# An attention slot cut into eight equal units, with its scores moved by half a slot and its normalisations on other engines

## The chip, the cores and the metric

The kernel runs on one core of a Trainium2 chip. The metric is the device time of one execution in microseconds (us), the median of the runs shown. Engine names: PE is TensorE (PEld its weight loads), DVE is VectorE, ACT is ScalarE, POOL is GpSimd, SP is SyncE, which here only issues DMAs.

## The reference, cut to what matters

Two layers, each with cross attention (16 heads of 8 columns) and an expert feed-forward part, on x of 32 batches x 128 tokens x 128 columns. The change touches the attention alone.

```python
x = x + tanh(g_xattn[0]) * L0_xattn(layernorm(x), ctx, ctx, Wq, bq, Wk, bk, Wv, bv, Wo, bo)
x = x + tanh(g_ffn[0]) * L0_ffn(layernorm(x), Wg, W1, W2)
x = x + tanh(g_xattn[1]) * L1_xattn(layernorm(x), ctx, Wq, Wkv)      # no biases, no Wo
x = x + tanh(g_ffn[1]) * L1_ffn(layernorm(x), gate_w, w1, b1, w2, b2)

# L0_xattn
Q, K, V = (query @ Wq.T + bq, key @ Wk.T + bk, value @ Wv.T + bv)    # each (B, 16, 128, 8)
out = softmax(Q @ K.T / sqrt(8)) @ V
return out @ Wo.T + bo
```

## The kernel before, in words

**Pairs and slots.** A layer's attention handles its 32 batches in 16 pairs. Each engine has its own program, written out slot by slot by `pair_slots` (slot numbers p = -4 to 17), and in one slot the engines work on pairs at different stages: n (four ahead: statistics of x), f (three ahead: normalised x and context are transposed, Q and K computed and split into a high and a low 16-bit part), r (two ahead: V, and Q and K read back from a scratch in DRAM in another layout), m (one ahead: maxima of the scores), a (the pair itself: scores, exponentials, first half of the value products), b (one behind: second half of the value products, output, new x and its statistics) and z (two behind: normalised new x, routing logits). Semaphores alone tie the engines; within an engine the order is the program's.

**Within a slot.** A pair has 8 steps i, one for each of 2 batches c and 4 groups g of 4 heads. `scores_for_maxima(i)` (four matmuls, L537) fills one of two banks MB, and DVE reduces it (`maxima(i)`, L750); step i waits until step i-2 of the other engine is read. `scores(i)` (one matmul of 512 columns, L524) fills one of two banks ST, and ACT takes its exponential into PT (L422); it too waits for step i-2. The maxima enter the scores as two further rows of the product: PE transposes MX, DVE splits it in two halves MH (L805, L807), and SP copies both into rows 96 and 97 of QS (`QS_N<-MH`, L308). `scores(0)` of a pair waits for that copy.

**Around the steps.** `values` (L627, 16 products, each of which fills 32 partitions of one of four column tiles, one head per column tile), `keep_av` (ACT copies the result to OT), `out_t` (four transposes back), `normalized` (DVE: reciprocal L832 and product L833) are done twice a pair, once for each batch. Then in layer 0 transposes of OK, a copy OKT and the product with Wo (L594), and on DVE `X = gate * PA + X` (L793) and the bias (L795). DVE also does both normalisations (L730, to XN and XN_N), the statistics (L721, L722, L725), the low part of Q and K (L813, L817) and the copy of V to VA with its bias (L770, L772). POOL turns variances into 1/sqrt (L364, L365: RSTD, RSTD_N) and copies XN_N to N (L370). SP issues, in this order in a slot: context CX (L279), reads of Q and K for r (L288, L289), three writes of the high parts for f (L295), the two copies of MH for m (L308), two writes of the low parts for f. In layer 0, two loads of 1040 KB of padding are issued ahead of slot 0 (`padding`, L273).

Of the kernel before, what the change touches and what calls it, by code (L numbers as in the profile page):

```python
# [11 lines left out]
ALU = mybir.AluOpType  # L12
# [62 lines left out]

class Chain:
# [35 lines left out]
def program(nc, at, x_in, ctx_in, gates_in, wsq_in, wg_in, vec_in, w0_in, w1_in, const_in,  # L112
# [7 lines left out]
    with ExitStack() as ctx:  # L120
# [3 lines left out]
        def sb(name, shape, dt=F32):  # L124
# [12 lines left out]
        VEC = sb("VEC", [P, 2 * D + 2])  # L137
# [16 lines left out]
        RSTD_N = sb("RSTD_N", [P, 2, 2])  # L154
        XN = sb("XN", [P, 2, 2 * D])
        XN_N = sb("XN_N", [P, 2, 2 * D])

# [9 lines left out]
        OT = sb("OT", [P, 2, 4 * P])  # L167
        RC = sb("RC", [P, 2, H])
# [40 lines left out]
         av_done, av_kept, o_t, o_kept, ok_t, ok_kept, wo_done, x_new, n_stats, n_rstd, n_norm, n_copied, n_t,  # L209
# [6 lines left out]
            shift0 shift1 s_banks exp_done av_done av_kept o_t o_kept ok_t ok_kept wo_done x_new n_stats n_rstd  # L216
            n_norm n_copied n_t n_kept lg_done lg_kept dve_own pool_own act_own set_dve set_act set_pool
# [23 lines left out]
        def pair_slots(layer, slot, begun=None):  # L241

            for p in range(-4, PAIRS + 2):
                if begun and p == 0:
                    begun()
                slot(lambda d: Pair(layer, (p + d) // 4, (p + d) % 4) if 0 <= p + d < PAIRS else None)  # L250

        def tile_slots(layer, slot):

            n = TILES[layer]
            for i in range(-2, n + 1):
                slot(lambda d: Tile(layer, i + d) if 0 <= i + d < n else None)

# [4 lines left out]
        def _(sp):  # L262
# [12 lines left out]
            def attention_slot(pair):  # L275
                if a := pair(4):
                    sp.wait_ge(front_t, before(a.g - 1))
                    settle(sp)
                    sp.dma_start(CX[:, a.u, :].rearrange("p (c d) -> p c d", c=2),  # L279
                                 ctx_in[bass.ds(a.b, 2), :, :].rearrange("c p d -> p c d")).then_inc(CXS[a.u], 16)  # L280
                if r := pair(2):
# [3 lines left out]
                    settle(sp)  # L285
                    rows = spread[r.u].rearrange("g j s d n -> j (s d) g n")
                    for j in range(J):
                        sp.dma_start(QS[24 * j:24 * j + 24, r.r, j:H:J, :], rows[j, :, :, 0:256]).then_inc(SPREAD[r.u], 16)  # L288
                    sp.dma_start(KS[0:96, r.r, :, :], spread[r.u].rearrange("g j s d n -> (j s d) g n")[:, :, 256:512]  # L289
                                 ).then_inc(SPREAD[r.u], 16)  # L290
                if f := pair(3):
# [8 lines left out]
                    settle(sp)  # L300
# [3 lines left out]
                if a := pair(1):  # L304
                    sp.wait_ge(m_split, a.g + 1)
                    settle(sp)
                    for part in range(2):
                        sp.dma_start(QS[96 + part:97 + part, a.r, :, :].rearrange("o h (c q) -> o (h c) q", c=2),  # L308
                                     MH[:, a.u, part, :]).then_inc(SHF[a.u], 16)
                if f := pair(3):  # L310
                    sp.wait_ge(hl_done, f.g + 1)
                    settle(sp)
# [38 lines left out]
        def _(pool):  # L351
# [10 lines left out]
            def rstd(ve, mv, to, done):  # L362
                settle(pool)
                chain.link(nc.gpsimd.tensor_scalar(out=ve, in0=mv, scalar1=LN_EPS, scalar2=None, op0=ALU.add))  # L364
                nc.gpsimd.tensor_tensor(out=to, in0=ve, in1=EXPO[:, :], op=ALU.pow).then_inc(done, 1)  # L365

            def attention_slot(pair):
                if z := pair(-2):
                    pool.wait_ge(n_norm, z.g + 1)
                    nc.gpsimd.tensor_copy(N[:, bass.ds(z.b, 2), 0:D],  # L370
                                          XN_N[:, z.u, :].rearrange("p (c d) -> p c d", c=2)).then_inc(n_copied, 1)
                if n := pair(4):
                    pool.wait_ge(x_stats, n.g + 1)
                    pool.wait_ge(x_norm, before(n.g - 1))
                    rstd(VE[:, :], MV[:, n.u, :, 1], RSTD[:, n.u, :], x_rstd)
                if b := pair(-1):
                    pool.wait_ge(n_stats, b.g + 1)
                    pool.wait_ge(n_norm, before(b.g - 1))
                    rstd(VE_N[:, :], MV_N[:, b.u, :, 1], RSTD_N[:, b.u, :], n_rstd)
# [16 lines left out]
            for layer in range(2):  # L396
                pair_slots(layer, attention_slot)
                expert_layer(layer)
# [3 lines left out]
        def _(act):  # L402
# [9 lines left out]
            def attention_slot(layer):  # L412
                def slot(pair):
                    a, b, z, f = pair(0), pair(-1), pair(-2), pair(3)

                    def exponentials(i):
                        c, g = i // G, i % G
                        if a:
                            act.wait_ge(s_banks, 8 * a.g + i + 1)
                            if g == 0:  # L420
                                act.wait_ge(av_done, before(2 * a.g + c - 1))
# [3 lines left out]
                    if b:  # L425
                        keep_av(b, 1)
                    exponentials(0)
                    exponentials(1)
# [4 lines left out]
                    exponentials(2)  # L433
                    if b and layer == 0:
                        act.wait_ge(ok_t, b.g + 1)
                        act.wait_ge(wo_done, b.g)
                        nc.scalar.activation(OKT[:, :], PA[:, 0:256], ACT.Copy).then_inc(ok_kept, 1)
                    exponentials(3)
                    if z:
                        act.wait_ge(n_t, z.g + 1)  # L440
                        act.wait_ge(lg_done, z.g)
# [669 lines left out]
```

## Time and profile before

| what | value |
|---|---|
| median of 3 runs | 944.74 us (943.28 to 947.07) |
| the profiled execution: its own time, and its span | 948.92 us, 947.1 us |
| attention of layer 0: from the first maxima matmul to the last logits | 33.0 to 246.5 us |
| attention of layer 1: the same | 451.7 to 652.1 us |
| busy of the span: PE, DVE, ACT, POOL | 60%, 54%, 37%, 32% |
| costliest group on DVE: maxima, L750, x256 | 168.7 us |
| costliest group on ACT: exponentials, L422, x256 | 148.6 us |

The span is one execution from its first to its last instruction; the time beside it also has what lies around it. A row of a timeline gives start and duration in us, engine, line, operation, and in brackets the idle time before it and what ended it. A matmul's duration is modelled and reaches beyond the start of the next one, and so do a little those of the other engines: what an instruction takes of its engine is the distance from its start to the next one's.

### The profile page before, as it was taken

What the parts mean: (1) busy time and instruction counts of PE and PEld (TensorE: products, weight loads), DVE (VectorE), ACT (ScalarE), POOL (GpSimd) and SP (SyncE); (2) the same over time, 40 slices, a digit from 0 to 9 for tenths busy, and PEclk for the clock granted to TensorE, in tenths of its full rate; (3) what the DMA queues carried; (4) which work ended last, traced back from release to release, by engine and by line L of the source; (5) the groups of instructions that cost most, each with busy time, mean ns of one, the idle gap of its engine ahead of it and who ended that gap; (6) DMA issues with size and microseconds to landing.
All of it is one profiled execution on the core that took longest, in us unless ns stands there. A gap on an engine that the chain in (4) does not pass through costs nothing.

```text
span 947.1 us, 17441 instructions
## 1 busy us (share of the span) xinstructions
PE 566.8 (60%) x5649; PEld 442.1 (47%) x5649; DVE 513.7 (54%) x1617; ACT 348.0 (37%) x731; POOL 298.4 (32%) x390
## 2 busy tenths in 40 slices
PE   1688888988200038812678888983000199999910
PEld 1456666665100027611456666652000099999910
DVE  3568888886588003414688888875500034344314
ACT  1156666656000013301356666663000055555500
POOL 5011111111002737731012222111577535545520
PEclk9999999999555559965799999996555599999965
DMA  7352223320000313345323333210221222222254
GB/s 234 92 168 78 77 76 81 81 70 3 1 0 14 96 59 97 102 141 216 90 79 84 85 82 82 78 26 1 70 65 51 62 57 69 74 74 69 61 159 125
DMA packets 88313, 76.48 MB, mean 81 GB/s; under 512 B 13600, under 2 KB 80032, under 8 KB 87648
## 3 DMA queue, kind: packets, MB, share of 16 engines
q1 hardware_dynamic: 80112, 57.11, 22.0%
q0 software_dynamic: 7040, 14.53, 4.7%
q10 hardware_dynamic: 1072, 3.73, 1.2%
q8 instruction: 47, 0.77, 0.3%
q14 instruction: 42, 0.34, 0.1%
HBM read 45.60 MB, written 33.46 MB: 83 GB/s over the span
## 4 chain that ended last, share of the span: by engine, by line
PE 34%; DVE 22%; DMA 13%; POOL 12%; issue 9%; SPq 6%; ACT 2%; ACTq 0%; DVEq 0%; POOLq 0%
POOL dispatched L386 10%; PE bank L680 8%; PE bank L690 8%; DVE MX L750 7%; PE bank L510 5%; PE bank L627 5%; DMA QS_N<-MH 4%; SPq L295 3%; PE bank L537 3%; POOL returned L393 2%; DVE PT L956 2%; PE bank L524 2%; DMA QS_N<-returned 2%; DMA CX<-in_ctx 2%; DVE XN_N L730 1%
## 5 line engine op out<-in xcount | busy, mean ns | idle before, releaser
L750 DVE TENSOR_REDUCE MX<-bank 128x4 f32<-128x512 f32 x256 | 168.7, 682 | 53.6 <-PE bank L537 51.1
L422 ACT ACTIVATE PT<-bank 128x512 f32<-128x512 f32 x256 | 148.6, 599 | 60.9 <-PE bank L524 59.3
L393 POOL DMA_INDIRECT returned<-PT,META_ROW x124 | 118.9, 959 | 113.8 <-DVE PT L1047 90.0
L482 ACT ACTIVATE XGT<-bank 128x256 f32<-128x256 f32 x62 | 23.8, 384 | 261.6 <-PE bank L510 261.6
L510 PE MATMUL bank<-CONST,PT 128*128 128x128 f32 x124 | 26.1, 294 | 148.9 <-issue 142.1
L537 PE MATMUL bank<-KS,QS_N 96*128 96x128 f16 x1024 | 99.2, 228 | 24.6 <-DVE MX L750 12.3
L524 PE MATMUL bank<-QS_N,KS 98*128 98x512 f16 x256 | 99.1, 389 | 21.8 <-DMA QS_N<-MH 20.2
L690 PEld LDWEIGHTS bank<-WALL,HT 128*128 128x128 f32 x808 | 98.6, 192 | 10.4 <-issue 7.5
L690 PE MATMUL bank<-WALL,HT 128*128 x808 | 101.4, 276 | 3.3 <-ACT HT L487 2.3
L537 PEld LDWEIGHTS bank<-KS,QS_N 96*128 96x128 f16 x1024 | 72.8, 102 | 63.6 <-DVE MX L750 34.0
L680 PE MATMUL bank<-XGT,XT_HL_WR 128*128 128x256 f32 x404 | 100.7, 389 | 0.0
L386 POOL DMA_INDIRECT dispatched<-N,SLOT x64 | 62.1, 970 | 94.1 <-DVE EX L1018 75.2
L510 PEld LDWEIGHTS bank<-CONST,PT 128*128 128x128 f32 x124 | 15.5, 149 | 153.7 <-issue 143.4
L1035 DVE COPY META_ROW<-PT 128x2 int32<-128x2 int32 x62 | 11.1, 179 | 137.0 <-DMA PT<-dispatched 111.3
L680 PEld LDWEIGHTS bank<-XGT,XT_HL_WR 128*128 128x128 f32 x404 | 74.2, 196 | 7.8
L627 PE MATMUL bank<-PT,VA 128*32 128x128 f32 x2048 | 69.2, 275 | 5.9 <-DVE X L795 5.9
L493 ACT ACTIVATE HT<-bank,XT_HL_WR 128x256 f32<-128x256 f32 x156 | 64.0, 472 | 21.4 <-PE bank L680 21.4
L627 PEld LDWEIGHTS bank<-PT,VA 128*32 128x32 f32 x2048 | 52.4, 109 | 20.3 <-issue 13.5
L364 POOL TENSOR_SCALAR VE<-MV 128x2 f32<-128x2 f32 x32 | 7.0, 220 | 170.0 <-DVE MV L725 164.7
L467 ACT ACTIVATE OT<-bank 128x512 f32<-128x512 f32 x64 | 38.2, 598 | 60.0 <-PE bank L627 60.0
L1043 DVE TENSOR_TENSOR PT<-bank,WALL 128x256 f32<-128x256 f32 x39 | 16.6, 425 | 72.8 <-PE bank L690 66.9
L370 POOL COPY N<-XN_N 128x256 f32<-128x256 f32 x32 | 12.7, 398 | 125.0 <-DVE XN_N L730 125.0
(169 smaller groups left out, 918.2 us busy)
## 6 DMA issues: line engine op xcount, KB each, us to landing
spread<-XT_HL_WR SPq DMA_DIRECT2D x128, 64.0 KB, 2.1
PT<-dispatched SPq DMA_DIRECT2D x62, 130.0 KB
QS_N<-spread SPq DMA_DIRECT2D x128, 48.0 KB
KS<-spread SPq DMA_DIRECT2D x32, 192.0 KB
WALL<-in_w SPq DMA_DIRECT2D x1, 4624.0 KB, 20.2
CX<-in_ctx SPq DMA_DIRECT2D x32, 128.0 KB, 2.3
spread<-XT_HL_WR SPq DMA_DIRECT2D x32, 128.0 KB, 2.3
dispatched<-in_pads SPq DMA_DIRECT2D x2, 1040.0 KB, 7.8
```

Of the source, the lines that this page charges most:

```text
L386: pool.indirect_dma_start(xs[layer][:, :], bass.IndirectOffsetOnAxis(ap=SLOT[:, k, b:b + 1], axis=0), (N, N2)[k][:, b, :], None).then_inc( ...
L393: pool.indirect_dma_start(ys[layer][:, :], bass.IndirectOffsetOnAxis(ap=META_ROW[:, a.f, c:c + 1], axis=0), YS[:, a.f, c, :], None).then_i ...
L422: nc.scalar.activation(PT[:, c, 4 * g:4 * g + 4, :].rearrange("p j q -> p (j q)"), ST[i % 2][:, :], ACT.Exp, scale=SCALE[layer]).then_inc( ...
L467: nc.scalar.activation(OT[:, c, :], PA[:, :], ACT.Copy).then_inc(av_kept, 1)
L493: last = nc.scalar.activation(HT[:, a.u, m, :], bank[2 * a.u + m // 2][:, TILE * (m % 2):TILE * (m % 2) + TILE], ACT.Gelu, bias=WR[:, a.t, ...
L510: return nc.tensor.transpose(to, of, ident[0:n, 0:n])
L524: nc.tensor.matmul(ST[i % 2][:, :].rearrange("p (j q) -> p j q", j=J), KS[0:98, a.r, g, c * P:(c + 1) * P], QS[0:98, a.r, J * g:J * g + J, ...
L537: last = nc.tensor.matmul(MB[i % 2][:, j * P:(j + 1) * P], QS[0:96, m.r, J * g + j, c * P:(c + 1) * P], KS[0:96, m.r, g, c * P:(c + 1) * P ...
L627: last = nc.tensor.matmul(PA[32 * g:32 * g + 32, j * P:(j + 1) * P], VA[:, a.r, c, J * g + j, :], PT[:, c, J * g + j, :], start=True, stop ...
L680: last = nc.tensor.matmul(bank[2 * a.u + m // 2][:, TILE * (m % 2):TILE * (m % 2) + TILE], WR[:, a.t, m * P:(m + 1) * P], XGT[:, a.u, :], ...
L690: last = nc.tensor.matmul(bank[6 + a.u][:, c * D:(c + 1) * D], HT[:, a.u, m, c * P:(c + 1) * P], WALL[:, bass.ds(r + (W1COLS[layer] + m * ...
L750: V.tensor_reduce(out=MX[:, m.u, 2 * J * g + c:2 * J * (g + 1):2], in_=MB[i % 2][:, :].rearrange("p (j k) -> p j k", j=J), op=ALU.max, axi ...
```

## The change

- **The slot.** Eight units, each of them `scores_for_maxima(i)` and one `scores`, then one or two further tasks: in units 0 to 3 steps 4 to 7 of pair b, in units 4 to 7 steps 0 to 3 of pair a. So a pair's scores begin four units later than before in the slot, and end in the next slot. Slots run to p = 18, and there is one more stage, y (three behind), for the logits.
- **The maxima's way.** MX is transposed in unit 0 of the slot after its maxima, DVE splits it behind `maxima(0)`, and SP issues its copy first in the slot, ahead of the reads, CX and all writes. `scores(a, 0)` in unit 4 waits for it.
- **Two heads in a column tile.** `head(g, j)` gives a new order of heads (columns of Wq, Wk and the biases are permuted on the host). VA has each head's 8 columns in the first or the last 8 of a pattern of 64, so that two heads are accumulated in the same 32 partitions. Both batches then fill one bank; one copy to OT, one set of four transposes, one reciprocal (128x32) and one product (128x256) take the place of two each.
- **Biases.** The bias of V is multiplied by Wo once at the start and added to bo and the gate, as BIAS. POOL adds BIAS to X in layer 0, after it has normalised the pair.
- **Engines.** Both normalisations leave DVE: XN is made by POOL, N by ACT (scale RSTD_N and offset OFFSET_N, which POOL makes). The copy of V to VA goes to ACT. XN_N and its copy are gone; PE transposes N.
- `settle` calls in these loops are gone.

```diff
-            for p in range(-4, PAIRS + 2):
+            for p in range(-4, PAIRS + 3):
...
# SP
             def attention_slot(pair):
-                if a := pair(4):
-                    sp.wait_ge(front_t, before(a.g - 1))
-                    settle(sp)
-                    sp.dma_start(CX[:, a.u, :].rearrange("p (c d) -> p c d", c=2),
...
+                if a := pair(0):
+                    sp.wait_ge(m_split, a.g + 1)
+                    for part in range(2):
+                        sp.dma_start(QS[96 + part:97 + part, a.r, :, :].rearrange("o h (c q) -> o (h c) q", c=2),
+                                     MH[:, a.u, part, :]).then_inc(SHF[a.u], 16)
...
# POOL
+                    if n:
+                        pool.wait_ge(x_stats, n.g + 1)
...
+                        for c in range(2):
+                            last = nc.gpsimd.tensor_scalar(out=XN[:, n.u, c * D:(c + 1) * D], in0=batch(n, c),
+                                                           scalar1=MV[:, n.u, c, 0:1], scalar2=RSTD[:, n.u, c:c + 1],
+                                                           op0=ALU.subtract, op1=ALU.mult)
+                        last.then_inc(x_norm, 1)
+                        if layer == 0:
...
+                            nc.gpsimd.tensor_tensor(out=two(n), in0=two(n), in1=BIAS[:, :].unsqueeze(1).broadcast_to([P, 2, D]),
+                                                    op=ALU.add).then_inc(x_bias, 1)
+                    if z:
+                        pool.wait_ge(n_stats, z.g + 1)
...
+                        nc.gpsimd.tensor_tensor(out=OFFSET_N[:, z.u, :], in0=MINUS[:, :], in1=RSTD_N[:, z.u, :],
+                                                op=ALU.mult).then_inc(n_rstd, 1)
...
# ACT
+                    exponentials(a, 1)
+                    if b:
+                        act.wait_ge(av_done, 2 * b.g + 2)
+                        act.wait_ge(o_t, b.g)
+                        nc.scalar.activation(OT[:, :], PA[:, :], ACT.Copy).then_inc(av_kept, 1)
...
+                    exponentials(a, 3)
                     if z:
-                        act.wait_ge(lg_done, z.g + 1)
-                        nc.scalar.activation(LG[:, bass.ds(z.b * E, 2 * E)], PO[:, 384:384 + 2 * E], ACT.Copy).then_inc(lg_kept, 1)
-                    exponentials(7)
+                        act.wait_ge(n_rstd, z.g + 1)
+                        for c in range(2):
+                            last = nc.scalar.activation(N[:, z.b + c, 0:D], batch(z, c), ACT.Identity,
+                                                        scale=RSTD_N[:, z.u, c:c + 1], bias=OFFSET_N[:, z.u, c:c + 1])
+                        last.then_inc(n_copied, 1)
...
# PE
+                    scores_for_maxima(0)
+                    scores(b, 4)
+                    if a:
+                        pe.wait_ge(m_read, 8 * a.g + 8)
+                        pe.wait_ge(hl_done, r.g + 1 if r else PAIRS * (layer + 1))
+                        transpose(PG[0:32, 256:256 + P], MX[:, a.u, :]).then_inc(m_t, 1)
...
+                    scores_for_maxima(7)
+                    scores(a, 3)
+                    if z:
+                        pe.wait_ge(n_copied, z.g + 1)
...
+                            last = transpose(PF[:, 256 + c * P:256 + (c + 1) * P], N[:, z.b + c, 0:D])
...
                     for j in range(J):
                         for g in range(G):
-                            last = nc.tensor.matmul(PA[32 * g:32 * g + 32, j * P:(j + 1) * P], VA[:, a.r, c, J * g + j, :],
-                                                    PT[:, c, J * g + j, :], start=True, stop=True)
+                            last = nc.tensor.matmul(PA[32 * g:32 * g + 32, 256 * c + P * (j // 2):256 * c + P * (j // 2) + P],
+                                                    VA[:, b.r, c, head(g, j), :], PT[:, c, J * g + j, :],
+                                                    start=(j % 2 == 0), stop=(j % 2 == 1))
```

The units' further tasks on PE: 0, MX's transpose, `values(b, 0)`, in layer 0 the transposes of OK for z; 1, the transposes of XN and CX for f; 2, in layer 0 the product with Wo for z, and the logits of y; 3, Q and K of f; 4, `values(b, 1)`; 5, V of r; 6, the transposes of OT for b; 7, those of N for z.

PE in layer 0, the last steps of a steady slot and the first of the next, before (MX, OT, OK, XN_N are the sources of transposes, L524 is `scores`, L537 `scores_for_maxima`):

```order
L524 MATMUL bank<-QS_N,KS 128x512 [waits exp_done]
L510 MATMUL bank<-CONST,MX 32x128 [waits m_read]
L524 MATMUL bank<-QS_N,KS 128x512 [waits exp_done]
L627 MATMUL bank<-PT,VA 32x128 [waits av_kept,x_new,v_kept,exp_done]
L627 MATMUL bank<-PT,VA 32x128 x15
L613 MATMUL bank<-WG,NT 128x8 [waits n_kept]
L613 MATMUL bank<-WG,NT 128x8
L524 MATMUL bank<-QS_N,KS 128x512 [waits exp_done]
L510 MATMUL bank<-CONST,OT 128x128 [waits o_kept,av_kept,lg_kept]
```

The same place in the changed kernel (L564 is `scores`, L576 `scores_for_maxima`):

```order
L564 MATMUL bank<-QS_N,KS 128x512 [waits exp_done]
L550 MATMUL bank<-CONST,OT 128x128 [waits x_new,av_kept]
L550 MATMUL bank<-CONST,OT 128x128 x3
L576 MATMUL bank<-KS,QS_N 128x128 [waits m_read]
L576 MATMUL bank<-KS,QS_N 128x128 x3
L564 MATMUL bank<-QS_N,KS 128x512 [waits exp_done]
L550 MATMUL bank<-CONST,N 128x128 [waits front_kept,n_kept,v_kept,n_copied]
L550 MATMUL bank<-CONST,N 128x128
```

The transposes of OT and of N stand behind one `scores` each; those of XN_N stood in the middle of the slot.

ACT in layer 0, the end of a steady slot in the changed kernel (L442 is the exponential, L484 the copy to OT, L490 that of V, L497 the normalisation):

```order
L442 ACTIVATE PT<-bank 128x512 [waits s_banks]
L484 ACTIVATE OT<-bank 128x512 [waits o_t,av_done]
L442 ACTIVATE PT<-bank 128x512 [waits s_banks]
L490 ACTIVATE VA<-bank 128x16x2x8 [waits av_done,v_done]
L442 ACTIVATE PT<-bank 128x512 [waits s_banks]
L497 ACTIVATE N<-X,OFFSET_N,RSTD_N 128x128 [waits n_rstd]
L497 ACTIVATE N<-X,OFFSET_N,RSTD_N 128x128
```

L490 and L497 were work of DVE and POOL.

## Rows read from the trace of the kernel before

**Rows 1.** Busy time by stretch (start:end, length, busy by engine, PEclk, DMA share, GB/s)

```profile
33.01:59.02 26.01, 19.25 (x146) 13.85 (x150) 15.98 (x40) 7.70 (x15) 1.85 (x4) 1.00 0.56 163
59.02:204.75 145.73, 129.91 (x1646) 94.85 (x1642) 126.95 (x378) 90.15 (x190) 25.44 (x57) 1.00 0.29 77
204.75:226.14 21.39, 17.77 (x247) 12.39 (x239) 17.24 (x46) 12.23 (x26) 2.55 (x7) 1.00 0.12 31
226.14:246.50 20.36, 13.07 (x150) 8.87 (x150) 7.11 (x26) 8.69 (x20) 3.56 (x8) 0.87 0.01 2
451.69:475.46 23.77, 16.76 (x146) 12.40 (x150) 15.60 (x37) 8.72 (x14) 1.85 (x4) 0.76 0.32 83
475.46:614.61 139.15, 120.72 (x1574) 86.44 (x1570) 119.68 (x342) 85.79 (x166) 28.88 (x57) 1.00 0.31 81
614.61:634.33 19.72, 16.21 (x234) 11.09 (x226) 16.48 (x43) 11.66 (x24) 2.27 (x7) 1.00 0.15 37
634.33:652.10 17.77, 11.87 (x138) 7.66 (x138) 6.26 (x24) 8.23 (x18) 3.70 (x8) 0.87 0.01 1
```

**Rows 2.** Groups by line in 59.02:204.75 (busy us, mean ns | idle before)

```profile
L750 DVE TENSOR_REDUCE MX<-bank 128x4 f32<-128x512 f32 x96 | 63.4, 681 | 17.0 <-PE bank L537 15.9
L730 DVE TENSOR_SCALAR XN<-X,MV,RSTD 128x128 f32<-128x128 f32 x24 | 7.1, 339 | 0.0
L770 DVE TENSOR_TENSOR VA<-bank,VEC 128x128 f32<-128x128 f32 x24 | 5.7, 280 | 0.0
L795 DVE TENSOR_TENSOR X<-X,VEC 128x256 f32<-128x256 f32 x12 | 5.1, 424 | 0.4
```

**Rows 3.** Timeline of PE in one steady slot of layer 0

```profile
113.72 0.38 PE L524 MATMUL bank<-QS_N,KS 98*128 98x512 f16 x1
113.94 0.39 PE L537 MATMUL bank<-KS,QS_N 96*128 96x128 f16 x4
114.16 0.66 PE L594 MATMUL bank<-WSQ,OKT 128*128 128x128 f32 x4
114.66 0.60 PE L600 MATMUL bank<-XT_HL_WR,WSQ 128*128 128x256 f32 x2
...
115.53 0.38 PE L524 MATMUL bank<-QS_N,KS 98*128 98x512 f16 x1
115.81 0.28 PE L510 MATMUL bank<-CONST,MX 128*32 128x128 f32 x1
115.94 0.38 PE L524 MATMUL bank<-QS_N,KS 98*128 98x512 f16 x1
116.76 1.08 PE L627 MATMUL bank<-PT,VA 128*32 128x128 f32 x32 [0.44 <-DVE X L795]
117.77 0.61 PE L613 MATMUL bank<-WG,NT 128*128 128x8 f32 x4
```

**Rows 4.** Timeline of ACT in the same slot

```profile
110.66 0.60 ACT L422 ACTIVATE PT<-bank 128x512 f32<-128x512 f32 x1 [1.56 <-PE bank L524]
...
116.45 1.08 ACT L422 ACTIVATE PT<-bank 128x512 f32<-128x512 f32 x2
```

**Rows 5.** Timeline: the maxima's way to the scores, in slot 5 and in slot 15

```profile
104.73 0.28 DVE L807 SCALAR_TENSOR_TENSOR MH<-bank,MH 32x128 f16<-32x128 f32 x1
...
106.48 1.17 SPq L308 DMA_DIRECT2D QS_N<-MH  x2
...
110.23 0.39 PE L524 MATMUL bank<-QS_N,KS 98*128 98x512 f16 x1 [0.74 <-DMA QS_N<-MH]
...
224.32 0.28 DVE L807 SCALAR_TENSOR_TENSOR MH<-bank,MH 32x128 f16<-32x128 f32 x1
...
227.79 0.39 PE L524 MATMUL bank<-QS_N,KS 98*128 98x512 f16 x1
```

**Rows 6.** Timeline and group of POOL: copy, and 1/sqrt in either layer

```profile
112.17 0.40 POOL L370 COPY N<-XN_N 128x256 f32<-128x256 f32 x1 [4.37 <-DVE XN_N L730]
115.71 0.72 POOL L365 TENSOR_TENSOR RSTD<-VE,EXPO 128x2 f32<-128x2 f32 x1
600.17 1.02 POOL L365 TENSOR_TENSOR RSTD<-VE,EXPO 128x2 f32<-128x2 f32 x1
```

## What I predict, and from what

> **What bounds the kernel now.** I began with the busy shares, cut by stretch [rows 1]. The twelve steady slots of layer 0 take 145.73 us, 12.14 each, those of layer 1 139.15, 11.60 each, all at the full granted clock. DVE is busy 126.95 of 145.73 us and PE's modelled busy is 129.91: two engines near full, in a loop. The groups on DVE say where its idle time is [rows 2]: 15.9 of 17.0 us of waiting before the maxima are for PE, so DVE runs about 90% of the time and waits about 1 us a slot for the first maxima of the next pair. PE's timeline shows its side [rows 3]: the value products wait 0.44 us for DVE's new X, and the first scores wait 0.74 for the copy of the maxima [rows 5]. The loop is thus DVE with PE, and the copy beside it. DMA (29% of the engines) bounds nothing in these stretches. Before and after them are stretches of another kind: a start (26.0 and 23.8 us) and a run-out (20.4 and 17.8 us) in which every engine waits for the next step of one chain [rows 1].
>
> **What leaves DVE.** Two normalisations of two instructions each, V's copy and the bias [rows 2]. By start distance (the mean less 0.09) these are 4 x 0.25, 2 x 0.19 and 0.34: 1.7 us. Merging the two reciprocals and products saves about 0.4 (two start-ups of the four; bound 0 to 0.5). DVE falls from 11.1 to about 9.0 us a slot, of which the eight maxima are 4.8. It stops being the bound, so the question is what is late next: PE.
>
> **PE's new slot, layer 0.** Distances of starts [rows 3]: one scores 0.22, one group of four maxima matmuls 0.22, four matmuls of 128x128 0.50 (I take it for four transposes too, half for two), Q and K 0.87, MX 0.13, sixteen value products 1.01. The second set of four transposes is gone; nothing else is, since two heads in a column tile leave the number of products as it was. Units 0 to 7 then take 0.44 for the pair of steps plus: 0.13 + 1.01 + 0.25; 0.50; 1.00; 0.87; 1.01; 0.50; 0.50; 0.25. That is 3.52 + 6.02 = 9.5 us of PE.
>
> Now the waits, with t = 0 at the slot's first maxima matmul. An exponential begins 0.43 us behind its scores (110.23 to 110.66) and the next can begin 0.48 after it (two take 1.08, one 0.60) [rows 4]; a hand-over otherwise costs 0.05.
> - Unit 2: the second scores stand at 2.05, their exponential at 2.48 to 3.08, the OKT copy (0.39) ends at 3.35, so the product with Wo starts at 3.40 and not 3.21: 0.2 lost.
> - Unit 4: the scores of a could start at 5.93. The maxima's last reduction of the slot before is over, MX is transposed at 0.44, DVE does one reduction and the split (0.6) until 1.7. I come to the copy below.
> - Unit 6: the exponential of unit 5 runs 7.81 to 8.41, the OT copy behind it to 8.89, so the four transposes start at 8.94 instead of 8.54: 0.4 lost.
> - Unit 7: the last scores at 9.66, their exponential 10.09 to 10.69, and behind it on ACT the two normalisations of N. The trace has no such instruction; with a scale and offset from SBUF I bound one between 0.25 and 0.47 us and take 0.37, since 128 columns are half the OKT copy's 256. They end at 11.2, and PE, which has nothing but the transposes of N in its queue, starts them at 11.25 rather than 9.88. This is the change's own new wait: 1.4 us, with all the next pair's maxima queued behind it.
>
> The slot ends at 11.5 us. The same walk in layer 1, without OK's transposes and Wo, has Q and K wait for the XT copy until 4.30 (0.4 lost), scores of a at 5.39, OT's transposes at 8.40, N's at 10.7: 10.95 us. Gains 12 x 0.64 = 7.7 and 12 x 0.65 = 7.8 us.
>
> **The copy of the maxima.** Before, it takes from the split's end at 105.01 to the scores at 110.23, 5.2 us, 1.5 of it because SP was still issuing three writes; issue is 1.17 and landing 2.6. With nothing ahead in slot 15 it is 3.2 in all (224.60 to 227.79) [rows 5]. Now SP waits for it first, and the last writes ahead were issued in the slot before; queued behind SP's wait are the reads, CX and the writes, all of which have several us to spare. With 3.2 to 3.8 the copy is there at 4.9 to 5.5: hidden in layer 0 (5.93), at the edge in layer 1 (5.39). I take it as hidden; its cover is 1.0 and 0.5 us at best.
>
> **POOL.** Its copy of 256 columns is 0.40, a tiny instruction 0.22, a power 0.72 [rows 6]. Normalising XN: two of 0.3 (bound 0.3 to 0.6); the bias, two inputs, at least 0.4 and up to 0.8, taken 0.7. With statistics at 4.7, XN is done near 6.7 and BIAS near 7.4, the statistics of z come at 7.7 and OFFSET_N at 9.5; ACT asks at 10.6. So POOL is hidden with 1 us to spare. A 1/sqrt of 1.02 appears in layer 1 [rows 6] and would take a third of that.
>
> The profile does not price two-input work on POOL. The Trainium skill (GPSIMD Engine Reference, "Engine selection") speaks against this part of the change: elementwise work belongs to VectorE, and two-input operations are about twice as slow on GpSimd. Its figure of 4497 ns for 2048 columns would give some 0.6 us for the bias, an estimate from that page that would leave the sum as it is.
>
> **Start, run-out.** In the start, XN of the second pair no longer stands behind DVE's low part, and a pair's first slot no longer holds all eight scores behind a copy. In layer 0 the padding now lies ahead of that copy in SP's queue instead of behind it, yet all of it begins sooner. I take -4 us for each start (bounds -7 and 0). Slots 13 and 14 (21.39 and 19.72 us): shorter slots, but with less for PE ahead of unit 4, the copy is no longer hidden; -0.6 and +0.8. The run-out is where the change pays. Scores begun in unit 4 end a slot later, and the chain from the last exponentials through values, OT, output, Wo, X, statistics, POOL (now four instructions, 1.8 us, for 1.1), N, its transposes, NT and logits has nothing beside it. Slot 15 ends at 9.5; from there I count values(b, 1) at 4.9, output 8.1, Wo 9.1, X 9.8, statistics to 11.4, POOL to 13.2, N 13.9, logits 16.4: 25.9 for 20.36. In layer 1, 9.4 + 13.1 = 22.5 for 17.77. So +5.6 and +4.7.
>
> **The sum.** Layer 0: -4 - 7.7 - 0.6 + 5.6 = -6.7. Layer 1: -4 - 7.8 + 0.8 + 4.7 = -6.3. Together -13.0 us. The profiled execution took 948.92, so 935.9 for one like it; the median of the runs is 4.2 lower, 944.74, and gives 932. The one more matmul and DVE step at the start are priced at nothing (0 to 0.5): POOL and the loads are beside them. Routing and experts are unchanged.
>
> **Rivals.**
> - *The loop closes tighter* (0.13): DVE's and POOL's hand-overs cost less, transposes take 0.44, N 0.25, and the starts give -6 each. Slots of 11.1 and 10.6, hence another 9 + 4: about 919, down to 912. For it: I rounded PE's costs up. Against it: the wait for N is a true chain.
> - *POOL or ACT late* (0.15): bias and XN at their upper bounds and slow powers eat the 1 us, and OFFSET_N comes 0.3 to 0.6 late, straight into PE's wait for N. 24 slots x 0.3 to 0.6 is 7 to 14: 939 to 946.
> - *Slower: the copy is not hidden* (0.12). If the copy still takes its 5.2 us after the split, because writes of the slot before are in front of it in the queue, the scores of a start at 6.9: +1.0 in layer 0 and +1.5 in layer 1, 30 us in all: 962. It decides for slower when split to scores passes about 4.8 us, between the 3.8 I expect and the 5.2 measured [rows 5]. Against it: 1.5 of the 5.2 were SP's own, and are gone by the order.
> - *It does not decouple* (0.08): some hand-over that I don't see holds the slots at 12.1 and 11.6, and only start and run-out change, -8 + 10: 945 to 948.
>
> **How the numbers follow.** The forecast's case holds 0.52, 921 to 941. The range takes in all but the last rival but one and the edge of the first: 912 to 950. About 0.5% is what can be told from no change, below 940.0 or above 949.5: faster 0.50 + 0.13 + 0.05 = 0.68; same 0.02 + 0.10 + 0.08 = 0.20; slower 0.12.
>
> **What would show it.** The distance of the first maxima of successive slots: 11.5 and 10.95. DVE idle some 2.5 us a slot. PE's largest wait before the transposes of N, for ACT, about 1.4 us, and one of 0.4 before OT's. No wait of the scores for the copy in full slots, but one in slot 14. Run-outs of 26 and 22.5 us. Wrong would be: waits of ACT for POOL before N, waits of PE for the copy in every slot, or a run-out as short as before.

## The result, and the profile after

The changed kernel takes **964.57 us** in the median of ten runs (958.22 to 972.96), for 946.63 in ten runs of the kernel before on the same chip: a ratio of 1.018 (95% interval 1.015 to 1.021). It is slower, by about 2%; I had forecast 932 us, and 950 as the upper end.

The profiled execution took 964.72 us with a span of 962.6, 15.5 longer than before. First, as in [rows 1], busy time by stretch of the kernel after (start:end, length, busy by engine, PEclk, DMA share, GB/s): start, twelve slots, slots 13 and 14, run-out, of layer 0 and then of layer 1. PEclk is the granted clock of PE: 1.00 is 2.4 GHz all the time, 0.50 is 1.2 GHz all the time.

```profile
33.22:56.14 22.92, 14.51 (x98) 11.55 (x99) 13.49 (x31) 5.58 (x12) 6.51 (x10) 0.85 0.60 179
56.14:202.88 146.74, 125.63 (x1582) 94.41 (x1580) 106.55 (x267) 94.59 (x210) 50.53 (x99) 0.95 0.29 78
202.88:225.23 22.35, 16.73 (x242) 12.10 (x241) 14.96 (x34) 12.94 (x29) 2.69 (x8) 1.00 0.08 23
225.23:253.95 28.72, 17.81 (x191) 12.02 (x188) 5.78 (x21) 12.99 (x31) 4.04 (x12) 0.76 0.01 1
459.31:475.21 15.90, 12.89 (x99) 10.36 (x99) 13.02 (x28) 6.29 (x11) 5.06 (x8) 0.80 0.43 121
475.21:622.14 146.93, 122.24 (x1516) 89.77 (x1514) 103.20 (x256) 87.44 (x186) 42.84 (x88) 0.92 0.29 79
622.14:641.86 19.72, 15.16 (x230) 10.76 (x229) 14.88 (x34) 12.60 (x27) 2.69 (x8) 1.00 0.09 24
641.86:667.46 25.60, 16.83 (x173) 11.00 (x170) 5.69 (x21) 12.15 (x28) 4.04 (x12) 0.66 0.01 1
```

Against the same lines of [rows 1] the lengths changed so: start -3.1, twelve slots +1.0, slots 13 and 14 +1.0, run-out +8.4; in layer 1 -7.9, +7.8, 0.0, +7.8; the rest +0.5. DVE is relieved as planned (106.55 us busy for 126.95), and yet the twelve slots are not shorter. The third column from the end tells the other half: in [rows 1] PEclk was 1.00 in the twelve slots, now it is 0.95 and 0.92, and in the run-outs 0.76 and 0.66 for 0.87.

Next the timeline of PE (start, duration, operation, idle time before it and what ended it) in two slots of layer 0, at unit 7 and what follows it.

```profile
136.50 0.44 PE L550 MATMUL bank<-CONST,N 128*128 128x128 f32 x2 [1.45 <-ACT N L497]
136.78 0.39 PE L576 MATMUL bank<-KS,QS_N 96*128 96x128 f16 x4
137.00 0.38 PE L564 MATMUL bank<-QS_N,KS 98*128 98x512 f16 x1
137.22 0.27 PE L550 MATMUL bank<-CONST,MX 128*32 128x128 f32 x1
...
145.84 0.66 PE L550 MATMUL bank<-CONST,OT 128*128 128x128 f32 x4 [0.29 <-ACT OT L484]
...
148.39 0.69 PE L550 MATMUL bank<-CONST,N 128*128 128x128 f32 x2 [1.45 <-ACT N L497]
148.87 0.64 PE L576 MATMUL bank<-KS,QS_N 96*128 96x128 f16 x4
149.30 0.63 PE L564 MATMUL bank<-QS_N,KS 98*128 98x512 f16 x1
149.73 0.42 PE L550 MATMUL bank<-CONST,MX 128*32 128x128 f32 x1
```

The wait of 1.45 us is there, in every slot with an N to transpose, where and as long as I had put it. But behind that of 148.39 PE takes twice as long: from the start of the four maxima matmuls to that of the scores 0.43 us for 0.22, and the rows show 0.64 for 0.39 and 0.63 for 0.38. From 148.39 to 151.00 PEclk is 0.50: PE works at its lower level, 1.2 GHz, for a part of the slot. The distances of the maxima's transposes say what it costs: 11.88 or 11.89 us in five successive slots, then 12.51, 13.32, 13.24, 13.23, 13.31; in layer 1 the slots are 11.5 to 13.02.

ACT before that wait, and the groups of POOL in the twelve slots of layer 0 (busy us, mean ns | idle before):

```profile
135.09 0.60 ACT L442 ACTIVATE PT<-bank 128x512 f32<-128x512 f32 x1 [0.42 <-PE bank L564]
135.58 0.87 ACT L497 ACTIVATE N<-X,OFFSET_N,RSTD_N 128x128 f32<-128x128 f32 x2
```

```profile
L379 POOL TENSOR_SCALAR XN<-X,MV,RSTD 128x128 f32<-128x128 f32 x22 | 17.5, 800 | 1.2
L387 POOL TENSOR_TENSOR X<-X,BIAS 128x256 f32<-128x256 f32 x11 | 8.0, 725 | 0.9
L396 POOL TENSOR_TENSOR RSTD_N<-VE_N,EXPO 128x2 f32<-128x2 f32 x11 | 7.9, 718 | 0.9
```

The two normalisations of N take 0.87 us together behind the last exponential, and those of XN 0.80 each on POOL, beyond my upper bound of 0.6.

### The profile page after: what moved, and what is told of

It is laid out like the page before. It is cut to its first block, busy times and chain, and to the rows that moved or that the text cites. A ratio compares the mean times of both kernels' runs of the same rounds, so it can differ in the third digit from the quotient of the medians.

```text
span 962.6 us, 16878 instructions
## 1 busy us (share of the span) xinstructions
PE 563.3 (59%) x5523; PEld 447.7 (47%) x5523; DVE 465.5 (48%) x1363; ACT 360.2 (37%) x795; POOL 358.4 (37%) x502
## 3 DMA queue, kind: packets, MB, share of 16 engines
q0 software_dynamic: 7040, 14.53, 4.5%
## 4 chain that ended last, share of the span: by engine, by line
PE 45%; POOL 14%; issue 11%; DVE 10%; DMA 8%; ACT 7%; SPq 3%; ACTq 1%; DVEq 0%; POOLq 0%
POOL dispatched L406 9%; PE bank L684 8%; PE bank L731 8%; PE bank L550 7%; PE bank L741 7%; PE bank L576 5%; PE bank L564 5%; POOL returned L413 3%; ACT N L497 3%; DVE PT L968 2%; ACT OT L484 2%; PE bank L631 2%; DMA QS_N<-returned 2%; PE bank L632 1%; DMA QS_N<-MH 1%
## 5 line engine op out<-in xcount | busy, mean ns | idle before, releaser
L792 DVE TENSOR_REDUCE MX<-bank 128x4 f32<-128x512 f32 x256 | 174.4, 687 | 113.8 <-PE bank L576 113.4
L442 ACT ACTIVATE PT<-bank 128x512 f32<-128x512 f32 x256 | 152.4, 599 | 151.6 <-PE bank L564 151.3
L576 PE MATMUL bank<-KS,QS_N 96*128 96x128 f16 x1024 | 104.8, 229 | 16.1 <-DMA KS<-spread 12.9
L550 PE MATMUL bank<-CONST,PT 128*128 128x128 f32 x124 | 26.0, 294 | 148.1 <-issue 142.0
L564 PE MATMUL bank<-QS_N,KS 98*128 98x512 f16 x256 | 101.5, 401 | 8.5 <-DMA QS_N<-MH 8.2
L576 PEld LDWEIGHTS bank<-KS,QS_N 96*128 96x128 f16 x1024 | 79.3, 104 | 37.1 <-DMA KS<-spread 15.9
L550 PEld LDWEIGHTS bank<-CONST,PT 128*128 128x128 f32 x124 | 15.5, 149 | 152.8 <-issue 143.3
L684 PE MATMUL bank<-PT,VA 128*32 128x128 f32 x2048 | 81.0, 307 | 2.8 <-ACT LG L466 2.8
L1047 DVE COPY META_ROW<-PT 128x2 int32<-128x2 int32 x62 | 11.1, 178 | 145.2 <-DMA PT<-dispatched 111.2
L684 PEld LDWEIGHTS bank<-PT,VA 128*32 128x32 f32 x2048 | 60.3, 122 | 25.8 <-issue 18.9
L379 POOL TENSOR_SCALAR XN<-X,MV,RSTD 128x128 f32<-128x128 f32 x64 | 50.8, 801 | 3.4
L393 POOL TENSOR_SCALAR VE_N<-MV_N 128x2 f32<-128x2 f32 x32 | 7.3, 227 | 103.4 <-DVE MV_N L779 103.0
## 6 DMA issues: line engine op xcount, KB each, us to landing
WALL<-in_w SPq DMA_DIRECT2D x1, 4624.0 KB, 20.7
```

The lines of the kernel that those rows point to most:

```text
L379: last = nc.gpsimd.tensor_scalar(out=XN[:, n.u, c * D:(c + 1) * D], in0=batch(n, c), scalar1=MV[:, n.u, c, 0:1], scalar2=RSTD[:, n.u, c:c ...
L442: nc.scalar.activation(PT[:, c, 4 * g:4 * g + 4, :].rearrange("p j q -> p (j q)"), ST[i % 2][:, :], ACT.Exp, scale=SCALE[layer]).then_inc( ...
L550: return nc.tensor.transpose(to, of, ident[0:n, 0:n])
L564: nc.tensor.matmul(ST[i % 2][:, :].rearrange("p (j q) -> p j q", j=J), KS[0:98, x.r, g, c * P:(c + 1) * P], QS[0:98, x.r, J * g:J * g + J, ...
L576: last = nc.tensor.matmul(MB[i % 2][:, j * P:(j + 1) * P], QS[0:96, m.r, J * g + j, c * P:(c + 1) * P], KS[0:96, m.r, g, c * P:(c + 1) * P ...
L684: last = nc.tensor.matmul(PA[32 * g:32 * g + 32, 256 * c + P * (j // 2):256 * c + P * (j // 2) + P], VA[:, b.r, c, head(g, j), :], PT[:, c ...
```

## Experiments

I compare the runs by three lengths, read from the starts of the transposes of MX (one in each slot) on PE's timeline: the slots (the usual distance in each layer), the twelve distances from the second to the fourteenth, and the run-out from the last of them to the first reduction of the routing. For before, after and the main variants they are

| kernel | median us (before on its chip) | slot L0 / L1 | 12 slots L0 / L1 | run-out L0 / L1 |
|---|---|---|---|---|
| before | 946.63 | 12.11 / 11.53 | 148.3 / 139.1 | 23.2 / 20.1 |
| after | 964.57 (946.63) | 11.89 or 13.3 / 11.5 to 13.0 | 146.6 / 146.9 | 28.5 / 25.4 |
| e2_filled_wait | 949.56 (948.75) | 11.89 / 11.47 | 141.5 / 137.0 | 26.8 / 22.1 |
| e1_n_later | 912.01 (948.75) | 10.67 / 10.45 | 127.0 / 124.2 | 26.2 / 21.4 |
| e3_n_on_dve | 906.99 (948.75) | 10.76 / 10.02 | 128.9 / 120.0 | 26.9 / 20.8 |
| k1_padding_last | 957.18 (946.02) | 11.89 / 11.5 to 12.9 | 142.0 / 145.3 | 30.7 / 25.4 |
| k2_best_plain | 898.66 (946.02) | 10.78 / 10.01 | 128.3 / 120.0 | 24.5 / 22.2 |

**The wait filled.** My theory: the wait itself is known and paid for, and PE's standing still in it brings the clock down on top. The edit leaves the wait's end where it is, and keeps PE busy until then:

```diff
                     scores(a, 3)
+                    if a:
+                        if f: pe.wait_ge(hl_done, f.g + 1)
+                        for _ in range(6):
+                            nc.tensor.matmul(PG[...], KS[0:98, a.r, 3, 0:P], QS[0:98, a.r, 12:16, 0:P], ...)
                     if z:
                         pe.wait_ge(n_copied, z.g + 1)
```

> Edit: the changed kernel, with six matmuls of 512 columns added in unit 7 ahead of PE's wait for N; they read Q and K of the pair at hand and write a bank whose result nobody reads. They take about 1.3 us and stand where PE idles for 1.45, so the wait for N in time stays where it was and only PE's idleness goes. Theory (the granted clock falls because PE stands still there): every slot is 11.9 us in layer 0 and 11.5 in layer 1, the clock is full through both loops, the total falls by 13 to 14 us against the changed kernel, to 950 to 952. Rival (the clock falls for load or for another reason): slots of 13 us are there as before or more often, total 962 to 968.

PE's timeline of e2_filled_wait, in unit 7 of the first slot and of a steady one, and its busy time by stretch of the two loops:

```profile
56.25 2.57 PE L670 MATMUL bank<-QS_N,KS 98*128 98x512 f16 x6
...
128.53 0.44 PE L550 MATMUL bank<-CONST,N 128*128 128x128 f32 x2 [0.16 <-ACT N L497]
```

```profile
59.09:200.56 141.47, 134.71 (x1653) 97.09 (x1652) 106.67 (x267) 94.66 (x209) 50.51 (x99) 1.00 0.30 80
472.65:609.66 137.01, 126.68 (x1587) 89.45 (x1586) 103.42 (x255) 87.58 (x186) 42.82 (x88) 1.00 0.31 84
```

More work on PE, and the kernel is 15 us faster: 949.56 us, ratio 1.001 to before (0.999 to 1.004), for 1.018. PEclk is 1.00, all slots from the fourth on are alike, and the full-clock slot of after, 11.89 and 11.47, stands alone. The twelve distances fall by 5.1 and 9.9 us, and the run-outs, where some of the clock stays lower, by 1.8 and 3.3. The added matmuls also stand in the first slots of a layer, in which there is no N to wait for yet, and there they cost: in the first slot of layer 0 they run at the lower level and take 2.4 us (56.25 to 58.65) of the 2.7 by which this start is longer, and the second slot of each layer is 10.88 us for 9.86. So the lowered clock itself cost about 17 us in the two loops of after. The Trainium skill (TensorE: Matmul & The Clock Gate, "A second HAM failure mode: psum-queue depth-cycling") tells of a kernel in which PE idles briefly but often and its clock goes to and fro between the two levels; the trace of after agrees, with 0.29 and 1.45 us idle in slots of 11.89. The filling also raises the share of time in which PE is busy; no run tells this from the length of the single wait.

**The wait taken away, in two ways.** In e1_n_later the transposes of N move from unit 7 to unit 0 of the next slot, behind the value products and OK's transposes. In e3_n_on_dve one part of the change is undone: DVE normalises N, by the lines below, and ACT's lines for it are out.

```diff
                     maxima(6)
+                    if z:
+                        dve.wait_ge(n_rstd, z.g + 1)
+                        for c in range(2):
+                            last = V.tensor_scalar(out=N[:, z.b + c, 0:D], in0=batch(z, c), ...)
+                        last.then_inc(n_copied, 1)
                     maxima(7)
```

> Edit: the changed kernel, with PE's transposes of N moved from unit 7 to unit 0 of the next slot, behind the first eight value products and OK's transposes. Nothing else changes. Theory (PE's 1.45 us wait for ACT's N costs its own length in every slot, and makes the granted clock fall to the 1.2 GHz level in about half of the slots behind it): the slots come down to 10.5 to 10.8 us in layer 0 and 10.1 to 10.4 in layer 1, the clock is granted at its full level through both loops, and the total is 925 to 935. Rival A (the clock falls for another reason, the shorter work of PE in a slot): the wait goes, full-clock slots of about 10.6 alternate with ones above 12, and the total is 943 to 955. Rival B (another hand-over stands right behind the wait and takes its place): slots stay at 11.5 to 11.9 with the idle time elsewhere, total 945 to 962.

> Edit: one part of the change undone alone: N is normalised on DVE again, between its seventh and eighth maxima of the slot, instead of on ACT behind the last exponential. Theory (ACT's N behind the last exponential is the end of PE's longest wait): PE's wait for N falls from 1.45 us to under 0.5, DVE gains 0.5 us a slot and has it to spare, slots of 10.7 to 11.1 and 10.2 to 10.6 us, no lowered clock, total 928 to 938. Rival (DVE is still so near to bound that its 0.5 us shows, or that N waits for it): slots of 11.4 or more, total 945 or more.

Both gained more than I expected: ratios 0.962 (0.959 to 0.964) and 0.957 (0.954 to 0.960). I had left out of both expectations that the run-outs shorten too, and had not added up the terms with care: twelve slots of 1.1 and 1.5 us less, the clock, and some 6 us in the run-outs of e3. PE's timeline of e3_n_on_dve at the same place, with DVE and ACT:

```profile
129.87 0.60 DVE L834 TENSOR_SCALAR N<-X,MV_N,RSTD_N 128x128 f32<-128x128 f32 x2
...
130.23 0.60 ACT L442 ACTIVATE PT<-bank 128x512 f32<-128x512 f32 x1 [0.42 <-PE bank L558]
130.39 0.68 DVE L786 TENSOR_REDUCE MX<-bank 128x4 f32<-128x512 f32 x1
...
130.53 0.44 PE L544 MATMUL bank<-CONST,N 128*128 128x128 f32 x2 [0.33 <-DVE N L834]
```

The same work on DVE ends 0.33 us after PE asks, and needs no exponential to be over first. So what made the changed kernel slow was the place of N on ACT, behind the last exponential of the slot. The eight equal units with their lag then take 10.76 and 10.02 us for 12.11 and 11.53 before.

**Both ways at once.**

> Edit: the kernel with N on DVE (e3_n_on_dve) and PE's transposes of N in unit 0 of the next slot (e1_n_later) at once. Theory (each takes the same wait away, so they don't add): slots of 10.5 to 10.8 us and 9.9 to 10.1, total 904 to 908. Rival (what is left in the slot of e3_n_on_dve, 10.76 us for 10.67 of e1_n_later in layer 0, is PE's remaining wait for N): 10.4 or less in layer 0, total 898 to 903.

Together they do no better than either: 917.52 us, ratio 0.967 (0.963 to 0.972) for 0.962 and 0.957. The slot of layer 0, 11.18, is longer than both (10.67 and 10.76), that of layer 1, 10.48, is as in e1. Neither theory had this. PE's timeline at the start of a slot, and DVE's before it:

```profile
120.58 0.60 DVE L834 TENSOR_SCALAR N<-X,MV_N,RSTD_N 128x128 f32<-128x128 f32 x2 [0.20 <-POOL OFFSET_N L397]
...
121.10 0.69 DVE L786 TENSOR_REDUCE MX<-bank 128x4 f32<-128x512 f32 x1
...
121.84 0.29 PE L544 MATMUL bank<-CONST,MX 128*32 128x128 f32 x1 [0.64 <-DVE MX L786]
```

With nothing to wait for in unit 7, PE comes sooner to the transpose of MX, and that needs DVE's eighth maxima, which now stand behind N, and N behind POOL's OFFSET_N. By these rows a wait that was parallel to another became the end of the chain; no run took it away.

**XN back on DVE**, from after (e8_xn_on_dve) and from e3_n_on_dve (g4_both_on_dve).

> Edit: one part of the change undone alone: XN is normalised on DVE again, behind its seventh maxima of the slot, and POOL keeps its reciprocal root, z's numbers and, now last, the bias. It takes two instructions of 0.80 us each from POOL. Theory (POOL was hidden in the steady slots, with ACT asking for OFFSET_N 0.9 us after it is there): the steady slots stay as they are, 11.9 and 11.5 us at full clock, the two run-outs and starts change by at most 2 us each, total 960 to 968. Rival (POOL's normalisations of 0.80 us, twice what was estimated, are what makes the changed kernel late): total 940 to 952.

> Edit: XN and N both normalised on DVE, in this order, between its seventh and eighth maxima; POOL keeps the powers, z's numbers and, last, the bias. All normalisations are thus back where they were before, with the slot of eight units. Theory (DVE has about 1.3 us to spare in each slot of e3_n_on_dve, and XN on POOL costs only in the starts, where e8_xn_on_dve began its steady slots 2 us sooner): steady slots within 0.2 us of e3_n_on_dve, starts 1 to 2 us shorter, total 903 to 907. Rival (DVE is the bound again at once): slots longer by 0.3 to 0.6, total 911 to 920.

From after it changes next to nothing: 963.02 us (ratio to before 1.015, 1.013 to 1.018), the full-clock slots 11.88 and 11.46 as before the edit. So POOL, though its XN takes 0.80 us and not 0.3, was hidden in the full slots of after. Within the same total, parts moved by more than the 2 us that I had allowed: the run-out of layer 0 is 32.6 us for 28.5, at PEclk 0.61 for 0.76, and the twelve slots of layer 1 142.9 for 146.9, with fewer of them lowered. On top of e3 the edit costs 12 us (919.18), slots of 11.54 and 10.53. The theory had nothing for it; its rival's total (911 to 920) came. DVE, POOL and PE of g4_both_on_dve:

```profile
132.72 0.59 DVE L828 TENSOR_SCALAR XN<-X,MV,RSTD 128x128 f32<-128x128 f32 x2
133.23 1.00 DVE L834 TENSOR_SCALAR N<-X,MV_N,RSTD_N 128x128 f32<-128x128 f32 x2
133.39 0.76 POOL L390 TENSOR_TENSOR X<-X,BIAS 128x256 f32<-128x256 f32 x1 [1.21 <-DVE XN L828]
...
134.29 0.44 PE L537 MATMUL bank<-CONST,N 128*128 128x128 f32 x2 [1.10 <-DVE N L834]
```

XN stands ahead of N on DVE, so N is 0.5 us later; and N takes 1.00 us instead of 0.60 while POOL adds the bias. PE waits 1.10. That POOL's work slowed DVE's is what the overlap suggests; no run took the two apart. PE waits these 1.10 us in ten slots of layer 0, and PEclk is 1.00 in all of them. That alone doesn't show that 1.10 us are harmless: k1_padding_last below has the waits of 1.45 us, and one lowered slot in its loop of layer 0.

**The start.** The first scores of layer 0 wait for the copy of the maxima, with SP's padding issued ahead of it. After, and then k1_padding_last, in which SP issues the padding in the run-out of layer 0:

```profile
41.98 1.25 SPq L285 DMA_DIRECT2D dispatched<-in_pads  x2
...
43.27 1.22 SPq L291 DMA_DIRECT2D QS_N<-MH  x2
...
51.58 0.61 PE L564 MATMUL bank<-QS_N,KS 98*128 98x512 f16 x1 [6.53 <-DMA QS_N<-MH]
```

```profile
43.35 1.22 SPq L291 DMA_DIRECT2D QS_N<-MH  x2
...
46.35 0.39 PE L564 MATMUL bank<-QS_N,KS 98*128 98x512 f16 x1 [0.83 <-DMA QS_N<-MH]
```

> Edit: the changed kernel, with SP's two padding transfers of 1040 KB each issued in the run-out of layer 0 instead of before its first full slot. Theory (they stand ahead of the copy of the first pair's maxima, and the first scores wait 6.5 us for it; without them the start of layer 0 gains as that of layer 1 did): that wait falls under 1.5 us, the start of layer 0 is 5 to 7 us shorter, the slots behind are unchanged, total 956 to 961. Rival (the reads of the next pairs or the writes ahead hold the start as well): under 2 us, 962 to 966.

957.18 us, as the theory had it. The first distance falls from 14.53 to 8.53 us, in layer 1 it is 7.6. The twelve slots of layer 0 had one of 13.4 us here for five above 12.5 in after, with the same code in them: where the clock falls differs from run to run. The run-out of layer 0, into which the padding moved, is 30.7 us for 28.5, at PEclk 0.67 for 0.76; in k2_best_plain below the padding stands there as well and the run-out is no longer than without it (24.5 for 25.2), so this speaks for the clock.

**The run-out.** From e3_n_on_dve, PE is kept busy in the last three slots (g1_runout_filled), or the last pair's eight scores all run in units 4 to 7 of the last full slot (g2_last_pair_early, whose edit on PE follows; ACT's is the same):

```diff
                     def scores(x, i):
+                        if x is a and a and not m:
+                            one(a, 2 * i); one(a, 2 * i + 1)
+                        elif not (x is b and not a):
+                            one(x, i)
```

> Edit: the kernel with N on DVE (e3_n_on_dve), with matmuls of 512 columns added at PE's waits in the last three slots of each layer (none in the steady slots); they read Q and K of the last pair and write a bank that nobody reads. Theory (the run-out of layer 0, 26.9 us at a granted clock of 0.51 in its second half, is longer than its chain because PE works at the 1.2 GHz level there): the clock stays at 0.9 or more, the run-out of layer 0 falls to 24 to 25.5 us and that of layer 1 from 20.8 to 20 to 20.5, the total by 2 to 4 us, to 903 to 905. Rival (the run-out is ACT's, DVE's and POOL's chain, and PE's clock is beside it, or the added matmuls stand in the way): the run-outs stay or grow, total 907 to 911.

> Edit: the kernel with N on DVE (e3_n_on_dve); in the last full slot of each layer, in which there are no maxima of a next pair left, the last pair's eight scores and exponentials all run in units 4 to 7, two to a unit, instead of four there and four a slot later. Theory (what the run-outs pay for is the lag: half of the last pair's scores and exponentials a slot late, with nothing beside them): each run-out gets 2 to 3 us shorter, total 901 to 904. Rival (the run-out's length is the chain from the last values to the logits, 14 to 16 us, and the scores are beside the pair before it): under 1 us each, total 905 to 908.

g1: 907.24 us, no gain, run-outs 26.4 and 20.7. But its trace doesn't bear out the rival either: in the last 13 us of the run-out of layer 0 the clock is 1.00 (0.50 in e3) and the values take 1.08 us for 1.93, and 2.7 us are saved there. Of these, 2.2 had been lost before the added matmuls began, in a stretch where the program is still that of e3:

```profile
209.37 1.94 PE L701 MATMUL bank<-PT,VA 128*32 128x128 f32 x32 [0.56 <-ACT LG L466]
```

There e3 has 1.08. And the first two slots of layer 1, which the edit doesn't touch, are 2.2 us longer in this execution than in that of e3. So what filling a run-out is worth stays open here. g2: 905.58 us, run-outs 25.2 and 20.1, so 1.8 and 0.7 us for the 2 to 3 expected: below what the timing tells apart, and less than the theory said.

**The best version.** N on DVE, the last pair early and the padding last; and that with filled waits.

> Edit: g2_last_pair_early (N on DVE, the last pair's scores in the last full slot) with the padding last as in k1_padding_last. Theory: the gains add, since they lie in different stretches: 905.6 less 5 to 7, total 899 to 901. Rival (the start's gain is given back in the slots behind it, or the padding holds up the routing behind layer 0): 904 or more.

> Edit: k2_best_plain with matmuls of 512 columns, whose results nobody reads, at PE's waits in the last four slots of each layer, now in the last full slot too, where the clock fell in g1_runout_filled before the added ones began. Theory (the clock costs some 2.5 us in the run-out of layer 0 and 1 in that of layer 1, and stays up now): 2 to 4 us below k2_best_plain. Rival (the added matmuls cost as much as they save): within 1 us of it or above.

**k2_best_plain takes 898.66 us**, 0.950 of before (0.948 to 0.951): it beats both kernels, and the gains add, about as the theory had it (899 to 901). (Its run-out of layer 1 is 22.2 us in the profiled execution, at PEclk 0.75, for 20.1 at 0.91 in g2, with the same program there: run-outs with equal code differ by 2 us where the clock differs.) The filled one has PEclk 1.00 through both run-outs and still takes 905.78. In the profiled executions (902.2 for 898.4 us of span) the run-outs are 0.2 and 1.5 us shorter, but the last slot of layer 1, in which added matmuls stand, takes 11.38 us for 9.01, and the second slot of layer 0 and the start of layer 1, which the edit doesn't touch, are 1.6 and 1.3 us longer. So the filling did not pay here; why the two untouched stretches are longer, and the rest of the 7 us between the medians, stays open.

## Why the prediction was wrong, point by point

- *PE's slot and its waits*: right in kind. Predicted 11.5 and 10.95 us, at full clock 11.89 and 11.46. The waits for N (1.4 predicted, 1.45) and for OT (0.4, 0.29) were named. The term that was too small is N on ACT: 0.87 for two, where I counted about 0.6; with the exponential 0.1 later, PE starts N's transposes at 11.61 and not 11.25. Over 24 slots the whole miss is 10.8 us; the second slot of each layer, 9.86 us in both, gives 3.6 of it back.
- **The failed step: "all at the full granted clock".** I read PEclk 1.00 in [rows 1] and took all durations of [rows 3] over to the new loop, without asking what a loop in which PE stands still for 1.45 us in each slot does to the clock. That costs 17.1 us in the two loops: 6.2 and 10.9 over what their slots take at full clock. It costs 5 more in the run-outs. e2_filled_wait bears it out, with 15 us less in the loops and 2 spent by the edit in the second slots. Together the misses on the slot (10.8 - 3.6 + 17.1) turn the forecast 15.5 us of gain into a loss of 8.8.
- *Start*: -4 each predicted, -3.1 and -7.9 measured. I wrote that the padding ahead of the copy was harmless since all begins sooner. It costs 6 us (k1). Without it both starts would have gained more than the 4 that I took.
- *Slots 13 and 14*: -0.6 and +0.8 predicted, +1.0 and 0.0 measured.
- *Run-out*: +5.6 and +4.7 predicted, +8.4 and +7.8 measured. Against e2_filled_wait, with most of its clock, 1.8 and 3.3 of that are the clock: +6.6 and +4.5 remain. The chain was counted well.
- *DVE*: 9.0 us a slot predicted, 8.9 measured (106.55 in twelve slots). I started from 11.1, but [rows 1] give 10.6, so the saving was 1.7 and not 2.1; it was not the limit, and nothing hung on it.
- *POOL*: XN outside my bound (0.80 for 0.3 to 0.6), the bias as taken (0.72 for 0.7, and more than the estimate of 0.6 beside it). Hidden nevertheless, as e8_xn_on_dve shows.
- *The copy of the maxima*: hidden in the full slots, as predicted; the wait forecast for slot 14 is 0.3 us in layer 1 and absent in layer 0. So the time of 962 that the slower rival gave is met by accident: its mechanism is absent, and its slots would have waited for DMA. None of my cases held the one that came.
- The sum: predicted -13.0, measured +15.5. The difference of 28.5 is made of: slots' length 10.8 less 3.6, clock in the loops 17.1, run-outs 5.9, slots 13 and 14 0.8, starts -3.0, the rest 0.5.

A second lesson stands in the change itself. I took PE's 1.4 us wait as given. It was the largest term in the change, and undoing that one part gives 58 us, the clock's share included.

## What to carry to other kernels

A forecast that puts a new idle stretch into every round of PE's loop must price PE's work at both clock levels, from rows at either; if PE has to wait anyway in every round, filling the wait can pay (e2, 15 us), but added matmuls cost where nobody waits (its first slots), and in the run-outs no gain came of them (g1, k3). Put the work that PE waits for on the engine where nothing late stands ahead of it, and look again at what comes last after each such move: two fixes for one wait made a third (g3). A transfer of a megabyte belongs behind every small one that somebody waits for: here that was worth 6 us.

## What the runs showed of the hardware

- The granted TensorE clock fell from 2.4 to 1.2 GHz in some of the steady slots, in which PE was idle once for 1.45 us and once for 0.29. Adding unused matmuls in the longer wait brought PEclk from 0.95 and 0.92 to 1.00 and the time down by 15 us. With identical code, the slots in which it fell differed between runs (five of twelve in after, one of twelve in k1, in layer 0).
- At the lower level PE went from the four maxima matmuls to the next in 0.43 us for 0.22; their rows show 0.64 for 0.39, and 32 value products 1.93 for 1.08.
- A TENSOR_SCALAR with two scalars from SBUF on 128x128 took 0.80 us on POOL, twice the copy of 128x256 [rows 6], and 0.30 on DVE (0.60 for two); two such as activations on ACT took 0.87 together.
- Two such on DVE took 1.00 us instead of 0.60 while POOL ran a TENSOR_TENSOR of 0.76 (g4); whether the one made the other slow was not tested.
